# Attention of a gated block: the product of exponentials and values, with two heads of a pair in the same 128 columns

## The chip, the cores and the metric

One Trainium2 chip, one of its cores. The metric is the device time of one execution, in microseconds (us). The kernel before has a median of 249.39 us in three runs (248.76 to 249.5).

## The reference

x has 32 batch entries of 128 tokens with 128 features. The context has the same shape. All is float32.

```
x = x + tanh(g_xattn) * xattn(layernorm(x), ctx, ctx)     # 16 heads of 8 features
x = x + tanh(g_ffn)   * ffn(layernorm(x))                 # 128 -> 512 -> 128, ternary weights

xattn: q, k, v = x W_q, ctx W_k, ctx W_v  (per head)
       attn = softmax(q k^T / sqrt(8)),  out = concat(attn v) W_o^T + b_o
ffn:   gelu(x W1^T + b1) W2^T + b2
```

What matters here is `attn v`: per entry and head, a 128 x 128 matrix of exponentials times the 128 x 8 values. The kernel doesn't normalize the exponentials first. It multiplies them with the values and, in a further column, with ones. That column is the sum of the exponentials, and the result is divided by it after the product.

## The kernel before, in words

One batch entry is one step of a software pipeline. `period(T, n)` exists for each engine and is called for n = -8 to 32; the middle 18 periods (n = 5 to 22) are a hardware loop of three rounds with six periods each. In period n the engines work on several entries at once: projections of entry n + 7, scores of entry n + 2, exponentials of n and n - 1, the turn of the attention result of n - 2, the output projection of n - 3, and so on. The order of the instructions on each engine is written out by hand in these functions, and semaphores tie the engines together (`after(engine, semaphore, T, m)` waits until the step of entry m is done).

For an entry, TensorE does this:
- `scores` (L792) four times: bf16 scores, four heads at a time, in pS. VectorE takes the row maxima of them (L608), GpSimd splits these in three bf16 parts (L371 to L377), TensorE turns them (L869), ScalarE copies them (L488), and a DMA of SyncE writes them below the queries (L291).
- `keyed_scores` (L805) four times: the scores again, with keys on the partitions and the maxima subtracted, in pT. ScalarE takes the exponential and writes `probs` (L449), four units of four heads each, 128 partitions (keys) x 512.
- `probs_v` (L821) twice, b = 0 and 1: each is four matmuls, j = 0 to 3. The stationary operand is `va` of a pair of heads, [128 keys, 17]: 8 value columns of either head and a column of ones. The moving operand are the exponentials of the two heads of the pair, 2 x 128 columns from the units 2b and 2b + 1. The result goes to the partitions 32j to 32j + 16 of pO and to 256 of its 512 columns. Half of it is of no use: values of one head under exponentials of the other.
- ScalarE copies all of pO to oT (L539, 128 x 512), and `turn_o` (L836) turns the four blocks of 128 columns to pR, each shifted by 8 columns for the second head, so that the useful columns of each head lie at the same place of its 32.
- VectorE takes the reciprocals of the 16 sums (L672) and multiplies (L681) into `on`; TensorE turns `on` (L844) and projects it (L851).

V is projected (L899) and copied by ScalarE from pA to `va` (L525). The ones in `va` are written once at the start, by a memset of the whole tile on VectorE (L564).

After entry 24 GpSimd also splits the finished x2 in two float32r halves for the feed-forward part (`split_x2`, L420 and L422), and after the last entry the feed-forward part runs by itself (L919 to L951, on VectorE L735 to L748).

Of the kernel before, what the change touches and what calls it, by code (L numbers as in the profile page):

```python
# [29 lines left out]
P = 128  # L30
D = 128
B = 32
H = 16
DK = D // H
# [5 lines left out]
QUAD = 4  # L40
UNITS = H // QUAD
PAIRS = H // 2
VW = 2 * DK + 1
VLAG = 3
PRING = 3
FILL = 6
# [1 line left out]
LEAD, LAG = 7, 5  # L48
RING = 6
# [21 lines left out]
ALU = mybir.AluOpType  # L71
# [13 lines left out]
def live(T, m):  # L85

    return not isinstance(T, int) or 0 <= m < B
# [46 lines left out]
def build(nc, x, ctxT, W_attn, W_ffn, rows, out, part_dram):  # L134
    with ExitStack() as es:
        def sb(name, shape, dt=F32):
            return es.enter_context(nc.sbuf_tensor(name, shape, dt))
# [4 lines left out]
        def sem(name):  # L142
            return es.enter_context(nc.semaphore(name))
# [21 lines left out]
        ident = sb("ident", [P, P])  # L165
# [11 lines left out]
        rest = sb("rest", [P, 2, 2, P])  # L177
        qa = sb("qa", [P, RING, H, P], BF16)
        ka = sb("ka", [P, RING, H, P], BF16)
        va = sb("va", [P, RING, PAIRS, VW])  # L180
        nmax = sb("nmax", [P, 2, H])
        nrest = sb("nrest", [P, 2, 2, H])
        npart = sb("npart", [P, 2, P // H, H], BF16)
# [1 line left out]
        pairs = sb("pairs", [P, 2 * P])  # L185
        nT = sb("nT", [NPART * H, 2, P], BF16)
        probs = sb("probs", [P, 2, UNITS, QUAD * P])
        oT = sb("oT", [P, 2, 4 * P])
        rden = sb("rden", [P, 2, H])
        on = sb("on", [P, 2, D])  # L190
        onT = sb("onT", [D, 2, P])
# [12 lines left out]
        pO = ps("pO", [P, 4 * P])  # L204
        pR = ps("pR", [P, 4 * P])
# [4 lines left out]
        def proj_bank(T, m):  # L210

            return pB if isinstance(T, int) and m < FILL and m % 2 else pA
# [5 lines left out]
        def hidden_bank(g, c):  # L218
# [12 lines left out]
        ident_zero, ident_made, identb_made, consts_made = (  # L231
            sem("ident_zero"), sem("ident_made"), sem("identb_made"), sem("consts_made"))
        pool_pad, dve_pad, act_pad, pairs_made = sem("pool_pad"), sem("dve_pad"), sem("act_pad"), sem("pairs_made")
        va_made, pO_made = sem("va_made"), sem("pO_made")
        gates_made, gated_made, x_biased = sem("gates_made"), sem("gated_made"), sem("x_biased")
        wsum_made, wtotal_made, wstep, w_made = sem("wsum_made"), sem("wtotal_made"), sem("wstep"), sem("w_made")

# [6 lines left out]
        xh_made, rest_made, rden_made, on_made = sem("xh_made"), sem("rest_made"), sem("rden_made"), sem("on_made")  # L244
        x2_made, bn2_done, mv2_done, stats_made = sem("x2_made"), sem("bn2_done"), sem("mv2_done"), sem("stats_made")

        exped, max_copied, o_copied, on_copied = sem("exped"), sem("max_copied"), sem("o_copied"), sem("on_copied")
        xh_copied, v_copied, first_made, x2_kept, xh2_copied = (
            sem("xh_copied"), sem("v_copied"), sem("first_made"), sem("x2_kept"), sem("xh2_copied"))
# [180 lines left out]
        def _(act):  # L430
# [2 lines left out]
            act.dma_start(w_ffn[:, :], W_ffn).then_inc(w_in, 16)  # L433
            act.wait_ge(small_in, 16)
            act.activation(tgate[:, :], gate, ACT.Tanh).then_inc(gates_made, 1)
            act.wait_ge(va_made, 1)

            def pad(rows, slot, value):

# [27 lines left out]
            def period(T, n):  # L467
                exp(T, n - 1, 2)
                exp(T, n - 1, 3)

                if isinstance(T, int) and n == B:
                    gelu(0, [0])

                m = n + LEAD
                if live(T, m):

                    if live(T, n + 1):
                        after(act, max_turned, T, n + 1)
                    else:
                        after(act, xh_turned, T, m)  # L480
                    act.copy(xhT[:, m % 2], proj_bank(T, m)[:, 0:P]).then_inc(xh_copied, 1)  # L481

                m = n + 1
                if live(T, m):
                    s = m % 2
                    after(act, max_turned, T, m)
                    landed(act, max_loaded, T, m - 2)
                    act.copy(nT[:, s], pAb[0:NPART * H, 0:P]).then_inc(max_copied, 1)  # L488

                if isinstance(T, int) and n == -LEAD:  # L490
                    act.wait_ge(pairs_made, 1)
                    pad(ka, 3, pairs)
                if isinstance(T, int) and n == -3:
                    act.wait_ge(consts_made, 3)
                    pad(qa, 5, zeros)
                if isinstance(T, int) and n in (-2, -1):
                    pad(ka, n + 6, pairs)

                m = n - 3
                if live(T, m):  # L500
                    after(act, x2_made, T, m)
                    act.copy(xs[:, entry(T, m), :], x2[:, m % 2]).then_inc(x2_kept, 1)

                m = n - 5
                if live(T, m):
                    after(act, xh2_turned, T, m)
                    e = entry(T, m)
                    act.copy(x2T[:, bass.ds(e * P, P)], pB[:, 0:P]).then_inc(xh2_copied, 1)
                exp(T, n, 0)

                m = n + LEAD

                if live(T, m - VLAG):
                    after(act, v_projected, T, m - VLAG)
                if live(T, m):
                    if m < VLAG:
                        after(act, projected, T, m)
                    stored_before(act, T, m)
                    act.copy(parts[:, m % PRING, :, 0], proj_bank(T, m)[:, 0:2 * P].rearrange("p (w s) -> p w s", w=2)  # L519
                             ).then_inc(first_made, 1)  # L520

                m = n + LEAD - VLAG
                if live(T, m):
                    after(act, pv_done, T, m - RING, 2)
                    act.copy(va[:, m % RING, :, 0:2 * DK],  # L525
                             proj_bank(T, n + LEAD)[:, 2 * P:3 * P].rearrange("p (j w) -> p j w", j=PAIRS)).then_inc(v_copied, 1)

                m = n - 2
                if live(T, m):
                    after(act, on_turned, T, m)  # L530

                    act.copy(onT[:, m % 2], pB[:, 0:P]).then_inc(on_copied, 1)
                exp(T, n, 1)

                m = n - 1
                if live(T, m):
                    after(act, pv_done, T, m, 2)
                    after(act, o_turned, T, m - 2)
                    act.copy(oT[:, m % 2], pO[:, :]).then_inc(o_copied, 1)  # L539

            def stored_before(eng, T, m):

# [18 lines left out]

        @block.vector
        def _(dve):
            dve.memset(va[:, :, :, :], 1.0).then_inc(va_made, 1)  # L564
            dve.memset(pairs[:, :], TWO_ONES).then_inc(pairs_made, 1)
            dve.wait_ge(ident_made, 1)
            dve.tensor_copy(identb[:, :], ident[:, :]).then_inc(identb_made, 1)  # L567
# [71 lines left out]
            def period(T, n):  # L639
# [7 lines left out]
                k = n - 3  # L647
# [9 lines left out]
                m = n + LEAD + 1  # L657
# [8 lines left out]
                m = n - 2  # L666
                if live(T, m):
                    after(dve, o_turned, T, m)

                    den = pR[:, :].rearrange("p (b c) -> p b c", b=2)[:, :, 2 * DK:2 * P]  # L670
                    den = den.rearrange("p b (r c) -> p b r c", r=2)[:, :, :, 0:97:32]
                    dve.reciprocal(rden[:, m % 2].rearrange("p (b r j) -> p b r j", b=2, r=2), den  # L672
                                   ).then_inc(rden_made, 1)

                if live(T, k):
# [2 lines left out]
                if live(T, m):  # L678
                    after(dve, rden_made, T, m)

                    dve.tensor_tensor(on[:, m % 2].rearrange("p (h k) -> p h k", h=H),  # L681
                                      pR[:, :].rearrange("p (h c) -> p h c", h=H)[:, :, 0:DK],
                                      rden[:, m % 2].unsqueeze(2).to_broadcast([P, H, DK]), ALU.mult
                                      ).then_inc(on_made, 1)
                if live(T, k):
                    after(dve, bn2_done, T, k)
                if live(T, n + LEAD + 1):
# [4 lines left out]
                m = n + LEAD - 1  # L692
# [23 lines left out]
                m = n + LEAD  # L716
                if live(T, m):
                    s = m % 2
# [54 lines left out]
        def _(pe):  # L773
# [35 lines left out]
            def probs_v(T, n, b):  # L809

                if not live(T, n):
                    return
                after(pe, exped, T, n, UNITS, 2 * b + 2)
                if b == 0:
                    if isinstance(T, int) and n == 0:
                        pe.wait_ge(pO_made, 1)
                    after(pe, v_copied, T, n)
                    after(pe, o_copied, T, n - 1)
                for j in range(4):
                    pr = probs[:, n % 2, 2 * b:2 * b + 2, j * P:(j + 1) * P]  # L820
                    mm = pe.matmul(pO[32 * j:32 * j + VW, b * 2 * P:(b + 1) * 2 * P].rearrange("p (r s) -> p r s", r=2),  # L821
                                   va[:, n % RING, 4 * b + j], pr, start=True, stop=True)
                mm.then_inc(pv_done, 1)

            def turn_o(T, n):

                if not live(T, n):
                    return
                after(pe, o_copied, T, n)
                after(pe, on_made, T, n - 1)  # L830
                if isinstance(T, int) and n == 0:
                    pe.wait_ge(wstep, 1)
                for b in range(2):
                    for r in range(2):
                        at = b * 2 * P + r * (P - DK)
                        mm = pe.transpose(pR[:, at:at + P], oT[:, n % 2, (2 * b + r) * P:(2 * b + r + 1) * P], ident[:, :])  # L836
                mm.then_inc(o_turned, 1)

            def turn_on(T, n):
# [214 lines left out]
```

## Time and profile before

| | |
|---|---|
| median of three runs | 249.39 us (248.76 to 249.5) |
| the profiled execution | 248.89 us, span 247.1 us |
| TensorE matmul | busy 220.1 us, 89% of the span, 2244 instructions |
| VectorE | 206.7 us, 84% |
| ScalarE | 165.0 us, 67% |
| GpSimd | 145.3 us, 59% |
| L821, the product with the values | 512 matmul records, 40.1 us busy, 385 ns mean |
| L836, the turn of its result | 128 matmul records, 21.0 us busy, 287 ns mean |
| L539, copy pO to oT | 32, 19.6 us busy, 613 ns mean |

PE is TensorE's matmul, PEld its weight loads, DVE is VectorE, ACT is ScalarE, POOL is GpSimd, SP is SyncE. A duration of a matmul record holds the latency of the array, so the records of one engine overlap, and what one costs in a stream is the distance between starts. A float32 matmul is two records.

### The profile page before, as it was taken

The numbers are of one execution on the slowest core, as the hardware profiler recorded it, in microseconds if no ns is written. First come the engines' busy times: TensorE is split into PE (matmuls) and PEld (weight loads), VectorE is DVE, ScalarE is ACT, GpSimd is POOL, SyncE is SP. The second block draws the span as 40 slices with busy tenths as digits, with TensorE's granted clock in tenths as the row PEclk, the third lists the DMA queues.
The fourth block names the chain that finished last, engine by engine and source line by source line (L and its number), as shares of the span: only waits on it lengthen the run. The fifth ranks groups of instructions, "written<-read, shape, count | busy, mean of one in ns | idle before, by whom it ended". The sixth has DMA issues, their size and how long they took to land.

```text
span 247.1 us, 7604 instructions
## 1 busy us (share of the span) xinstructions
PE 220.1 (89%) x2244; PEld 157.0 (64%) x2246; DVE 206.7 (84%) x592; ACT 165.0 (67%) x431; POOL 145.3 (59%) x323
## 2 busy tenths in 40 slices
PE   5684989989999999999999999989989995989972
PEld 1353656767778777877778777856655562656741
DVE  4885687878989899899989998897774879999993
ACT  2442356767878878778878887867769863557631
POOL 7543577557777677776777678798843339230000
PEclk9998699999999999999999999999999997699997
DMA  4967776587646656556565566543000000012114
GB/s 120 324 163 196 215 200 190 174 222 184 178 123 199 185 172 169 175 177 170 155 196 155 172 184 173 170 144 102 2 6 5 0 3 0 25 39 66 42 44 127
DMA packets 41913, 33.02 MB, mean 134 GB/s; under 512 B 28384, under 2 KB 36448, under 8 KB 41888
## 3 DMA queue, kind: packets, MB, share of 16 engines
q1 hardware_dynamic: 41456, 31.86, 45.4%
q10 hardware_dynamic: 432, 0.86, 1.1%
q8 instruction: 12, 0.20, 0.4%
q14 instruction: 13, 0.11, 0.1%
HBM read 23.92 MB, written 8.39 MB: 131 GB/s over the span
## 4 chain that ended last, share of the span: by engine, by line
PE 26%; POOL 18%; issue 18%; DVE 15%; SPq 12%; DMA 5%; ACT 2%; POOLq 1%; DVEq 0%; ACTq 0%
SPq L315 6%; DVE hhi L735 6%; PE pO L821 5%; PE pS L792 4%; PE pT L805 4%; PE pR L836 3%; POOL parts L396 3%; DVE hlo L739 3%; POOL parts L408 3%; SPq L311 2%; POOL rstd L356 2%; DMA qa<-nT 2%; POOL xs L385 2%; DVE res L748 2%; POOL x2lo L422 2%
## 5 line engine op out<-in xcount | busy, mean ns | idle before, releaser
L608 DVE TENSOR_REDUCE nmax<-pS 128x4 f32<-128x512 f32 x128 | 87.3, 686 | 19.3 <-PE pS L792 17.6
L449 ACT ACTIVATE probs<-pT 128x512 f32<-128x512 f32 x128 | 77.5, 618 | 2.4 <-PE pT L805 1.9
L356 POOL TENSOR_TENSOR rstd<-ve,mhalf 128x1 f32<-128x1 f32 (+1 forms) x43 | 28.1, 654 | 56.6 <-DVE ve L628 55.6
L792 PE MATMUL pS<-ka,qa 96*128 96x128 bf16 x512 | 50.7, 224 | 3.5 <-DMA ka<-part_dram 3.0
L805 PE MATMUL pT<-qa,ka 128*128 128x128 bf16 x512 | 49.3, 220 | 1.9 <-DMA qa<-nT 1.7
L792 PEld LDWEIGHTS pS<-ka,qa 96*128 96x128 bf16 x512 | 33.8, 99 | 16.4 <-DVE nmax L608 7.7
L805 PEld LDWEIGHTS pT<-qa,ka 128*128 128x128 bf16 x512 | 37.2, 98 | 5.0 <-DMA qa<-nT 1.8
L821 PE MATMUL pO<-probs,va 128*17 128x256 f32 x512 | 40.1, 385 | 0.1
L739 DVE TENSOR_TENSOR hlo<-hT,hhi 128x512 fp32r<-128x512 f32 x32 | 26.0, 814 | 1.1
L481 ACT COPY xhT<-pA 128x128 f32<-128x128 f32 x29 | 7.7, 265 | 22.5 <-PE pA L869 21.4
L396 POOL TENSOR_TENSOR parts<-rest,zeros 128x256 bf16<-128x256 f32 x29 | 21.1, 728 | 1.5 <-DVE rest L722 1.5
L836 PEld LDWEIGHTS pR<-ident,oT 128*128 128x128 f32 x128 | 13.5, 141 | 13.3 <-issue 13.1
L836 PE MATMUL pR<-ident,oT 128*128 128x128 f32 x128 | 21.0, 287 | 0.0
L408 POOL TENSOR_TENSOR parts<-rest,parts 128x256 bf16<-128x256 f32 x29 | 19.5, 672 | 0.6
L539 ACT COPY oT<-pO 128x512 f32<-128x512 f32 x32 | 19.6, 613 | 0.0
L457 ACT ACTIVATE hT<-pS,w_ffn 128x512 f32<-128x512 f32 x16 | 10.9, 690 | 8.9 <-DVE hlo L739 4.7
L519 ACT CAST parts<-pA 128x256 bf16<-128x256 f32 x29 | 10.8, 372 | 8.8 <-PE pA L899 7.9
L403 POOL TENSOR_SCALAR xh<-x,negmean,rstd 128x128 f32<-128x128 f32 x32 | 15.2, 477 | 0.5
L735 DVE CAST hhi<-hT 128x512 fp32r<-128x512 f32 x32 | 15.2, 475 | 0.0
L385 POOL TENSOR_TENSOR xs<-xs,gated_b_o 128x128 f32 (+1 forms) x32 | 14.6, 455 | 0.0
L781 PE MATMUL pT<-zeros,identb 128*128 128x512 bf16 x34 | 12.2, 468 | 2.3 <-DVE identb L567 2.2
L851 PE MATMUL pB<-w_attn,onT 128*128 128x128 f32 x64 | 14.1, 302 | 0.0
(115 smaller groups left out, 469.3 us busy)
## 6 DMA issues: line engine op xcount, KB each, us to landing
qa<-part_dram SPq DMA_DIRECT2D x32, 288.0 KB
ka<-part_dram SPq DMA_DIRECT2D x96, 96.0 KB
part_dram<-parts SPq DMA_DIRECT2D x32, 192.0 KB, 2.9
ctx_sb<-ctxT SPq DMA_DIRECT2D x16, 128.0 KB, 3.4
out<-res SPq DMA_DIRECT2D x7, 256.0 KB, 2.2
xs<-x SPq DMA_DIRECT2D x2, 384.0 KB, 6.5
w_ffn<-W_ffn ACTq DMA_DIRECT2D x1, 514.5 KB, 6.8
qa<-nT SPq DMA_DIRECT2D x32, 12.0 KB
```

The costliest lines, as they stand in the source:

```text
L356: pool.tensor_tensor(rstd[:, s, which], ve[:, 1 - s, which], mhalf[:, which], ALU.pow).then_inc(rstd_made, 1)
L396: pool.tensor_tensor(parts[:, m % PRING, :, 1], rest[:, s], zeros[:, :].rearrange("p (w s) -> p w s", w=2), ALU.add).then_inc(mid_made, 1)
L408: pool.tensor_tensor(parts[:, m % PRING, :, 2], rest[:, s], parts[:, m % PRING, :, 1], ALU.subtract).then_inc(parts_made, 1)
L449: act.activation(probs[:, n % 2, u], pT[u % 2][:, :], ACT.Exp, scale=float(DK) ** -0.5).then_inc(exped, 1)
L539: act.copy(oT[:, m % 2], pO[:, :]).then_inc(o_copied, 1)
L608: dve.tensor_reduce(nmax[:, m % 2, u * QUAD:(u + 1) * QUAD], pS[u % 2][:, :].rearrange("p (h s) -> p h s", h=QUAD), AX.X, ALU.max, negate= ...
L735: dve.tensor_copy(hhi[:, g % 2, c], hT[:, c]).then_inc(h_high, 1)
L739: dve.tensor_tensor(hlo[:, g % 2, c], hT[:, c], hhi[:, g % 2, c].bitcast(F32), ALU.subtract).then_inc(h_split, 1)
L792: mm = pe.matmul(pS[u % 2][:, j * P:(j + 1) * P], qa[0:MROW, n % RING, h], ka[0:MROW, n % RING, h], start=True, stop=True)
L805: mm = pe.matmul(pT[u % 2][:, j * P:(j + 1) * P], ka[:, n % RING, h], qa[:, n % RING, h], start=True, stop=True)
L821: mm = pe.matmul(pO[32 * j:32 * j + VW, b * 2 * P:(b + 1) * 2 * P].rearrange("p (r s) -> p r s", r=2), va[:, n % RING, 4 * b + j], pr, sta ...
L836: mm = pe.transpose(pR[:, at:at + P], oT[:, n % 2, (2 * b + r) * P:(2 * b + r + 1) * P], ident[:, :])
```

## The change

A pair's two heads are accumulated into the same 128 columns of pO. Each of the two has a stationary operand of 18 columns of its own: for the first head values, zeros, one, zero; for the second zeros, values, zero, one. Both are windows of 18 in a row of 52 elements in `va`. Of each pair the first matmul starts the sum and the second adds to it. The loop over the two heads is the outer one, over the four strips of partitions the inner one. pO then holds 256 useful columns; 256 are copied to oT, and turn_o has two transposes without a shift. The order of the heads in the weights of q, k and v is changed on the host. `va` gets zeros and ones from four memsets at the start.

```diff
-            dve.memset(va[:, :, :, :], 1.0).then_inc(va_made, 1)
+            dve.memset(va[:, :, :, 0, :], 0.0).then_inc(va_zero, 1)
+            dve.memset(va[:, :, :, 1, 0:DK + 2], 0.0).then_inc(va_zero, 1)
+            dve.wait_ge(va_zero, 2)
+            dve.memset(va[:, :, :, 0, 2 * DK:2 * DK + 1], 1.0).then_inc(va_made, 1)
+            dve.memset(va[:, :, :, 1, DK + 1:DK + 2], 1.0).then_inc(va_made, 1)
...
-                    act.copy(va[:, m % RING, :, 0:2 * DK],
-                             proj_bank(T, n + LEAD)[:, 2 * P:3 * P].rearrange("p (j w) -> p j w", j=PAIRS)).then_inc(v_copied, 1)
+                    act.copy(va[:, m % RING, :, :, 0:DK],
+                             proj_bank(T, n + LEAD)[:, 2 * P:3 * P].rearrange("p (j r k) -> p j r k", j=PAIRS, r=2)
+                             ).then_inc(v_copied, 1)
...
-                    act.copy(oT[:, m % 2], pO[:, :]).then_inc(o_copied, 1)
+                    act.copy(oT[:, m % 2], pO[:, 0:2 * P]).then_inc(o_copied, 1)
...
-                    den = pR[:, :].rearrange("p (b c) -> p b c", b=2)[:, :, 2 * DK:2 * P]
-                    den = den.rearrange("p b (r c) -> p b r c", r=2)[:, :, :, 0:97:32]
-                    dve.reciprocal(rden[:, m % 2].rearrange("p (b r j) -> p b r j", b=2, r=2), den
+                    turned = pR[:, 0:2 * P].rearrange("p (q c) -> p q c", q=PAIRS)
+                    dve.reciprocal(rden[:, m % 2].rearrange("p (q r) -> p q r", q=PAIRS), turned[:, :, 2 * DK:VW]
...
-                for j in range(4):
-                    pr = probs[:, n % 2, 2 * b:2 * b + 2, j * P:(j + 1) * P]
-                    mm = pe.matmul(pO[32 * j:32 * j + VW, b * 2 * P:(b + 1) * 2 * P].rearrange("p (r s) -> p r s", r=2),
-                                   va[:, n % RING, 4 * b + j], pr, start=True, stop=True)
+                for r in range(2):
+                    for j in range(4):
+                        pair = va[:, n % RING, 4 * b + j].rearrange("p r w -> p (r w)")
+                        mm = pe.matmul(pO[32 * j:32 * j + VW, b * P:(b + 1) * P], pair[:, r * VW:(r + 1) * VW],
+                                       probs[:, n % 2, 2 * b + r, j * P:(j + 1) * P], start=(r == 0), stop=(r == 1))
...
-                    for r in range(2):
-                        at = b * 2 * P + r * (P - DK)
-                        mm = pe.transpose(pR[:, at:at + P], oT[:, n % 2, (2 * b + r) * P:(2 * b + r + 1) * P], ident[:, :])
+                    mm = pe.transpose(pR[:, b * P:(b + 1) * P], oT[:, n % 2, b * P:(b + 1) * P], ident[:, :])
```

## Rows read from the trace of the kernel before

**Rows 1.** The page: busy time with share and instructions; granted TensorE clock in 40 slices.

```profile
PE 220.1 (89%) x2244; PEld 157.0 (64%) x2246; DVE 206.7 (84%) x592; ACT 165.0 (67%) x431; POOL 145.3 (59%) x323
...
PEclk9998699999999999999999999999999997699997
```

**Rows 2.** Busy time by stage: us, busy of each engine (instructions), clock, DMA, GB/s.

```profile
61.00:156.00 95.00, 94.95 (x1214) 73.54 (x1207) 85.19 (x282) 76.23 (x227) 71.03 (x171) 1.00 0.61 172
156.00:182.00 26.00, 23.92 (x306) 16.64 (x304) 21.35 (x65) 19.09 (x52) 19.82 (x44) 1.00 0.32 92
182.00:197.00 15.00, 14.10 (x136) 8.80 (x133) 9.84 (x37) 13.00 (x30) 6.18 (x12) 1.00 0.01 2
```

**Rows 3.** Chain of waits, one period: start, us, engine, tile, line.

```profile
65.00 0.22 PE pA L892 x2
...
65.78 0.56 PE pO L821 x8
...
68.18 0.59 PE pR L836 x4
68.77 0.11 PE pA L879
...
70.78 0.32 PE pO L821
```

**Rows 4.** L821 alone in short stretches: us, busy PE, busy PEld (instructions).

```profile
121.30:121.34 0.04, 0.04 (x4) 0.04 (x8) 1.00 0.72 285
...
121.53:121.56 0.03, 0.03 (x8) 0.00 (x0) 1.00 0.23 51
```

**Rows 5.** Timeline of TensorE's weight loads: start, us, line, tiles, idle time before.

```profile
121.30 0.13 PEld L821 LDWEIGHTS pO<-probs,va 128*17 128x17 f32 x8
121.86 0.23 PEld L792 LDWEIGHTS pS<-ka,qa 96*128 96x128 bf16 x4 [0.42 <-DVE nmax L608]
...
123.70 0.43 PEld L836 LDWEIGHTS pR<-ident,oT 128*128 128x128 f32 x4 [0.42 <-issue]
```

**Rows 6.** Waits, 60 to 156 us: total us, times, longest.

```profile
PEld pR L836 <- issue: 8.0, 19, 0.4
...
DVE nmax L608 <- PE pS L792: 7.8, 18, 0.7
...
ACT xhT L481 <- PE pA L869: 13.6, 19, 0.8
...
POOL rstd L356 <- DVE ve L628: 20.4, 19, 1.5
```

**Rows 7.** Chain of waits behind 158 us.

```profile
166.22 1.25 POOL x2lo L422
```

**Rows 8.** Two of ScalarE's instructions: ns min/median/max.

```profile
L539 ACT COPY oT<-pO x32: 593/620/622, 40.5 to 194.8; 128x512 f32<-128x512 f32 x32
...
L519 ACT CAST parts<-pA x29: 372/372/373, 8.3 to 156.1; 128x256 bf16<-128x256 f32 x29
```

**Rows 9.** Timeline of SyncE's queue, one period.

```profile
111.39 0.80 SPq L311 DMA_DIRECT2D qa<-part_dram  x1
112.23 2.03 SPq L315 DMA_DIRECT2D ka<-part_dram  x3
114.48 0.36 SPq L275 DMA_DIRECT2D ctx_sb<-ctxT  x1
114.89 0.80 SPq L291 DMA_DIRECT2D qa<-nT  x1
115.98 0.38 SPq L296 DMA_DIRECT2D part_dram<-parts  x1
```

**Rows 10.** Timeline of VectorE at the start.

```profile
0.98 0.74 DVE L564 MEMSET va<- 128x816 f32 x1 [0.98 <-PEq L1044]
1.72 0.27 DVE L565 MEMSET pairs<- 128x256 f32 x1
...
4.00 0.29 DVE L663 BATCH_NORM_STATS2 st<-xs 128x6 f32<-128x128 f32 x1 [1.89 <-DMA xs<-x]
```

More of the change, by code:

```diff
@@ L42 @@
 PAIRS = H // 2
-VW = 2 * DK + 1
+VW = 2 * (DK + 1)
+VSTEP = VW + DK
 VLAG = 3
@@ L179, in build @@
         ka = sb("ka", [P, RING, H, P], BF16)
-        va = sb("va", [P, RING, PAIRS, VW])
+        va = sb("va", [P, RING, PAIRS, 2, VSTEP])
         nmax = sb("nmax", [P, 2, H])
@@ L187, in build @@
         probs = sb("probs", [P, 2, UNITS, QUAD * P])
-        oT = sb("oT", [P, 2, 4 * P])
+        oT = sb("oT", [P, 2, 2 * P])
         rden = sb("rden", [P, 2, H])
@@ L233, in build @@
         pool_pad, dve_pad, act_pad, pairs_made = sem("pool_pad"), sem("dve_pad"), sem("act_pad"), sem("pairs_made")
-        va_made, pO_made = sem("va_made"), sem("pO_made")
+        va_zero, va_made, pO_made = sem("va_zero"), sem("va_made"), sem("pO_made")
         gates_made, gated_made, x_biased = sem("gates_made"), sem("gated_made"), sem("x_biased")
@@ L435, in _ @@
             act.activation(tgate[:, :], gate, ACT.Tanh).then_inc(gates_made, 1)
-            act.wait_ge(va_made, 1)
+            act.wait_ge(va_made, 2)
             def pad(rows, slot, value):
@@ L679, in period @@
                     after(dve, rden_made, T, m)
[L681 to L684, printed above, removed]
+                    dve.tensor_tensor(on[:, m % 2].rearrange("p (q r k) -> p q r k", q=PAIRS, r=2),
+                                      turned[:, :, 0:2 * DK].rearrange("p q (r k) -> p q r k", r=2),
+                                      rden[:, m % 2].rearrange("p (q r) -> p q r", q=PAIRS).unsqueeze(3)
+                                      .to_broadcast([P, PAIRS, 2, DK]), ALU.mult).then_inc(on_made, 1)
                 if live(T, k):
@@ L1028 @@
     a = {k: np.asarray(v) for k, v in inputs.items()}
-    W_attn = [a["L0_xattn_W_" + w].transpose(1, 2, 0).reshape(D, D) for w in "qk"]
-    W_attn.append(a["L0_xattn_W_v"].reshape(2, 2, 4, D, DK).transpose(3, 0, 2, 1, 4).reshape(D, D))
+    W_attn = [a["L0_xattn_W_" + w].reshape(2, 4, 2, D, DK).transpose(3, 4, 0, 2, 1).reshape(D, D) for w in "qk"]
+    W_attn.append(a["L0_xattn_W_v"].transpose(1, 0, 2).reshape(D, D))
     W_attn.append(a["L0_xattn_W_o"].T)
```

## The prediction

> **What bounds the kernel now.** I read the page's busy shares first: TensorE is busy for 89% of the span and runs at the full granted clock in almost every slice [rows 1]. A share is an average, so I cut the span into stages [rows 2]. From 61 to 156 us TensorE shows 94.95 us of work in 95.00, VectorE 85.19, ScalarE 76.23 and GpSimd 71.03: the stage in which the attention of one batch entry after the other is computed is bound by TensorE and by nothing else. The chain of waits says the same where it runs through this stage: from 65.78 to 70.78, one period of the schedule, it holds only TensorE pieces, one behind the other, and repeats at exactly 5.00 us [rows 3]. The wait list of that stage counts 19 turns of pR, so the stage is 19 periods long [rows 6]. Behind it lies another stage: from 156 to 182 the chain is on GpSimd, which splits x2, the longer half of it in 1.25 us per period [rows 7], and TensorE has idle time (23.92 of 26.00) [rows 2]. From 182 to 197 ScalarE is the fullest (13.00 of 15.00), TensorE near it (14.10, though these records overlap). From 197 on there is only the feed-forward part, in which no line of this change runs. So the question is what the change does to TensorE's 5.00 us, times 19, and a little in the last entries.
>
> **What TensorE does at the changed places.** Two pieces per period are the product of exponentials and values (L821), 0.56 us each in the chain, and one is the turn of its result (L836), 0.59 us [rows 3]. A float32 matmul shows as two matmul instructions, so the four matmuls of one L821 block are 8 records. They go to four strips of 32 columns of the array, and they run side by side: eight weight loads and four matmuls lie within 0.04 us of 121.30, and the next four matmuls start from 121.53 on [rows 4]. One round of four strips over 256 moving columns so takes 0.22 to 0.23 us. Then the array has to empty: the weight load of the next full-width product starts at 121.86 after 0.42 us in which no weight load ran, and the same 0.42 us stands ahead of the turn of pR at 123.70 [rows 5]. I read the block as 0.23 (first round to second) + 0.33 (second round to the next weight load) = 0.56.
>
> **What is removed.** turn_o issues two transposes in place of four. Among other full-width work one float32 transpose takes 0.11 us (L879 at 68.77) [rows 3]; the 0.59 us of L836 are the emptying of the strips ahead of it and four of these. Two fewer: 2 x 0.11 = 0.22 us less per period. ScalarE's copy pO to oT takes 620 ns for 512 columns; the cast of 256 columns from PSUM takes 372 ns [rows 8]. I take that: 0.25 us less per entry on ScalarE. In the 19 periods it is hidden (ScalarE waits 13.6 us in 19 waits for pA alone) [rows 6], so it counts only at the end.
>
> **What is added.** Each block of L821 has eight matmuls of 128 moving columns in place of four of 256: 16 matmul records for 8 and 16 weight loads for 8. The columns that stream through a strip are the same. What I have to price is the number of rounds: four rounds of 128 columns in place of two of 256. The trace doesn't show a strip with more than two rounds. The bounds of one short round: from below, the full-width float32 matmul of 128 columns, 0.11 us (0.22 for two) [rows 3], which is also half of the 0.22 to 0.23. From above, a weight load that can't start before the strip's matmul has streamed: 0.11 plus one weight load, of which all eight together span 0.13 us with 0.04 between their first and last start, so 0.09 to 0.10 each [rows 5]: 0.205. I take 0.12: the round of 256 is about 0.01 longer than twice the 0.107 that streaming takes at the full-width rate, I charge that 0.01 to each round, and all eight weight loads of the old block had started while the first matmuls ran [rows 4], so a load ahead of its turn is what this trace shows. The new block: three steps of 0.12 to the last round, then 0.33 less the 0.11 by which the last round is shorter: 0.36 + 0.22 = 0.58 against 0.56 (0.556 before rounding, so I count +0.03). Two blocks: +0.06 us per period. With 0.11 it is 0, with 0.205 it is +0.56. One more weight column (18 for 17) I count at nothing.
>
> The rule in the Trainium skill that speaks against the change stands in "TensorE: Matmul & The Clock Gate", section "Part 3: Packing small matmuls": a weight load runs beside matmuls in flight only when it goes to other rows of the array. All weights of L821 use all 128 rows, so by that rule every further weight load would be exposed. The trace disagrees for the second load of a strip (the eight loads of [rows 4]). For the third and fourth no row here shows it. By the rule the sum would come out as that of rival (b) below, 256 us.
>
> **The period.** 5.00 - 0.22 + 0.06 = 4.84 us, if nothing else is late at 4.84. VectorE waits for the scores 18 times, 7.8 us in total, 0.43 each; GpSimd 20.4 us in 19 waits, over 1 us each [rows 6]; both have more than the 0.16 to give. The DMA queue of SyncE is the nearest: from 111.39 it issues 0.80, 2.03, 0.36, 0.80 and 0.38 us of transfers, which with the gaps fills a period; the 0.38 of the store of parts starts 0.29 us after the transfer before it ends, because it waits for GpSimd's parts [rows 9]. That is 4.7 without the wait, and the context load (0.36) comes in every second period only. 4.84 fits, with little to spare. On VectorE, reciprocal and multiply read the same 16 and 128 elements as before; v's copy on ScalarE moves the same 128 columns. No queue gets a new wait: the same semaphores guard the same steps.
>
> **The sum.** 19 periods x 0.16 = 3.0 us. The GpSimd-bound periods behind them gain nothing, they only start earlier. In the last three entries (182 to 197) ScalarE is nearly full, three copies x 0.25 = 0.75 us, against which TensorE's longer blocks stand; half of it, 0.4 us. At the start VectorE fills va with four memsets of 1248, 480, 48 and 48 elements in place of one of 816. From 738 ns for 816 and 272 for 256 elements [rows 10] the rate is 0.83 ns per element and 0.06 us for each: 1.10 + 0.46 + 0.10 + 0.10 = 1.76, so 1.0 us more, and VectorE idles 1.89 us for x just behind [rows 10]. Hidden; without that cover it would cost 1.0. But the bfloat16 identity, on which TensorE's warming matmuls wait, comes 1.0 us later, too, and the first high-clock stretch could start later; I put 0 there and 0.4 into the range. Profiled execution: 248.89 us, of which 247.1 are the span and 1.8 lie around it; 248.89 - 3.4 = 245.5. The median of the runs is 0.5 above the profiled one, so 246.0.
>
> **Rivals.** (a) Another engine takes over above 4.84. SyncE's queue is the candidate, since its sum with the context load is 4.7 and parts, GpSimd and its transfers are tied to it in turn; if the period stays at 4.95, the gain is 19 x 0.05 + 0.4 = 1.4 us: 248.0. Against it: its waits are longer than what is asked for. (b) Slower: in a strip the third and fourth weight load don't run beside the matmul ahead of them. A round is then 0.205, a block 3 x 0.205 + 0.22 = 0.835, the period 5.00 - 0.22 + 2 x 0.28 = 5.34, and 19 x 0.34 = 6.5 us plus some 0.5 in the other periods: 256. The side turns where a round takes 0.147 (0.22 = 2 x (3 x 0.147 + 0.22 - 0.55)). For it: four strips of three or more rounds were never seen here, and the instruction count doubles. Against it: the loads of [rows 4], and full-width streams such as L892, where loads keep up with 0.11 us. (c) Half of that: rounds near 0.147, because starts of 16 pairs in four strips get in each other's way; no change, 249.0.
>
> **How the numbers follow.** Forecast 0.70, (a) 0.12, (b) 0.13, (c) 0.05. The forecast's own range: rounds of 0.11 give 19 x 0.22 + 0.4 = 4.6 us, 244.8; rounds of 0.14 give 19 x 0.04 + 0.4 = 1.2, 248.2, though I hold over 0.13 unlikely (247.0). The range that is to hold 8 in 10 runs from 244.6 to 248.3: it takes in (a), and leaves (b), (c) and the ends of the forecast out. A change under 0.3% (0.75 us) can't be told from none here. Faster 0.70 + 0.11 = 0.81, within it 0.06, slower 0.13.
>
> **What would show it.** Right: the chain of waits through 65 to 110 us repeats at 4.84; L836 two matmuls per period; L821 16 records per block in four rounds, 0.12 apart; from the last round to the next weight load 0.22; the stage from 156 on starts 3 us earlier and has the same length. Wrong: rounds of 0.2 us (b), TensorE idle ahead of the scores or ahead of a DMA's landing (a), or a first stage that is longer by the 1.0 us of memsets.

## The result, and the profile after

The changed kernel takes 242.36 us (median of four runs, 241.56 to 243.48) against 249.29 us: a ratio of 0.972, 95% interval 0.968 to 0.976. The changed kernel was run again twice, in other sessions: 243.54 and 243.18 us, against 248.67 and 249.48 us of the kernel before in the same sessions, ratios of 0.977 (0.969 to 0.986) and 0.977 (0.972 to 0.983). Some sets hold one or a few executions in a slower state of the chip; the ratios leave these out, the medians don't. Faster was forecast, and it is; but 246.0 was predicted and the range ended at 244.6. The gain is 6.9 us in the first comparison and, by the ratio, 5.7 us in each of the two others, where 3.4 were expected. The profiled execution took 242.14 us, with a span of 240.3 us.

The page of the changed kernel: part 1, and from part 5 the line of the product (L827 answers to L821 of before).

```profile
PE 213.0 (89%) x2694; PEld 164.3 (68%) x2694; DVE 209.1 (87%) x595; ACT 161.2 (67%) x431; POOL 145.9 (61%) x323
...
L827 PE MATMUL pO<-probs,va 128*18 128x128 f32 x1024 | 40.5, 276 | 0.0
```

TensorE shows 450 matmul records more than before [rows 1] and is busy 7 us less. The product's records doubled to 1024; what they cost is read from starts, not from the busy time. The chain of waits shows one period, as [rows 3] did:

```profile
65.74 0.56 PE pO L827 x16
66.30 0.37 PE pR L840 x2
66.67 0.11 PE pA L883
...
68.69 0.56 PE pO L827 x16
69.25 0.33 PE pS L797 x4
...
70.53 0.54 PE pO L827 x13
```

From 65.74 to 70.53 is a period of 4.79 us; the chain is again nothing but TensorE. The turn is 0.37 for 0.59 (a float32 transpose is one record, not two, so x2 are two transposes), and the blocks are 0.56 as before although each is 16 records. Now the product's records alone, in short stretches of the block that begins at 70.46 (us, busy PE, busy PEld with the instructions that overlap the stretch; the answer to [rows 4]):

```profile
70.45:70.50 0.05, 0.04 (x4) 0.04 (x8) 1.00 0.45 102
70.50:70.58 0.08, 0.08 (x4) 0.08 (x8) 1.00 0.49 109
70.58:70.61 0.03, 0.03 (x8) 0.03 (x6) 1.00 0.38 85
70.61:70.69 0.08, 0.08 (x8) 0.08 (x4) 1.00 0.20 42
70.69:70.72 0.03, 0.03 (x12) 0.03 (x6) 1.00 0.53 154
70.72:70.80 0.08, 0.08 (x12) 0.08 (x4) 1.00 0.49 170
70.80:70.83 0.03, 0.03 (x12) 0.01 (x2) 1.00 2.47 290
```

Four matmul records start by 70.50, the next four between 70.58 and 70.61, then four between 70.69 and 70.72 and the last four between 70.80 and 70.83 (x12 there, because the first round's records have ended). Two sets of weight loads (x8) lie at the start; the third begins 0.002 us behind the second round's matmuls and the fourth 0.002 behind the third's, so each runs beside matmuls. From its first matmul to its last the block has 0.360 us: 0.020 of stagger, a first step of 0.122 and two of 0.109. These steps are the same in all 38 blocks of the middle stage, within 0.002. A step of 0.109 is also the distance between the starts of two float32 transposes at full width (71.190 and 71.299 just behind this block). The next full-width load starts 0.201 after the last matmul, so a block is 0.562 long, against 0.556. In the kernel before, the one step of a block is 0.228, which is 2 x 0.109 and 0.010 more: the extra 0.01 belongs to the first step of a block, and not to every round.

The page's rule that was weighed in the prediction (the Trainium skill, "TensorE: Matmul & The Clock Gate", section "Part 3: Packing small matmuls": a weight load overlaps only when it goes to other rows) isn't borne out here: all 16 loads of a block use the same 128 rows and none adds time that the starts show: the steps that have a load beside them are the same 0.109 us.

The stages again, cut at the weight load for the turn of `on` of entries 3, 22 and 31, first the kernel before, then the changed one (us, busy PE, PEld, DVE, ACT, POOL, then clock, DMA, GB/s):

```profile
60.45:156.03 95.58, 95.53 (x1219) 73.84 (x1217) 85.77 (x285) 76.67 (x228) 71.03 (x171) 1.00 0.60 172
156.03:197.61 41.58, 38.60 (x438) 25.60 (x435) 31.73 (x102) 32.59 (x83) 26.43 (x57) 1.00 0.20 58
```

```profile
58.71:150.45 91.74, 91.72 (x1486) 78.10 (x1483) 86.23 (x285) 74.57 (x228) 71.35 (x172) 1.00 0.64 179
150.45:190.68 40.23, 36.50 (x556) 27.20 (x553) 31.94 (x102) 31.16 (x83) 26.68 (x58) 1.00 0.24 63
```

The span is shorter by 6.8 us: 1.74 ahead of entry 3's turn, 3.84 in the 19 periods, 1.35 behind them, and -0.1 in the feed-forward part.

### The profile page after: what moved, and what is told of

Same layout as the page of the kernel before. It is cut to its first block, busy times and chain, and to the rows that moved or that the text cites. A ratio compares the mean times of both kernels' runs of the same rounds, so it can differ in the third digit from the quotient of the medians.

```text
span 240.3 us, 8505 instructions
## 1 busy us (share of the span) xinstructions
PE 213.0 (89%) x2694; PEld 164.3 (68%) x2694; DVE 209.1 (87%) x595; ACT 161.2 (67%) x431; POOL 145.9 (61%) x323
## 4 chain that ended last, share of the span: by engine, by line
PE 28%; POOL 18%; issue 17%; DVE 17%; DMA 8%; SPq 8%; ACT 1%; POOLq 1%; DVEq 0%
PE pO L827 7%; DVE hhi L740 6%; PE pT L810 5%; PE pS L797 5%; SPq L316 4%; DMA part_dram<-parts 3%; DVE hlo L744 3%; POOL parts L397 3%; POOL parts L409 2%; POOL rstd L357 2%; PE pR L840 2%; DMA ctx_sb<-ctxT 2%; POOL xs L386 2%; DMA qa<-nT 2%; DVE res L753 2%
## 5 line engine op out<-in xcount | busy, mean ns | idle before, releaser
L450 ACT ACTIVATE probs<-pT 128x512 f32<-128x512 f32 x128 | 76.7, 605 | 5.1 <-PE pT L810 1.2
L827 PE MATMUL pO<-probs,va 128*18 128x128 f32 x1024 | 40.5, 276 | 0.0
L810 PEld LDWEIGHTS pT<-qa,ka 128*128 128x128 bf16 x512 | 36.5, 98 | 3.5 <-DMA qa<-nT 1.1
L827 PEld LDWEIGHTS pO<-probs,va 128*18 128x18 f32 x1024 | 22.5, 97 | 7.6 <-issue 0.4
L744 DVE TENSOR_TENSOR hlo<-hT,hhi 128x512 fp32r<-128x512 f32 x32 | 25.5, 797 | 1.1
L740 DVE CAST hhi<-hT 128x512 fp32r<-128x512 f32 x32 | 15.9, 496 | 0.0
L727 DVE TENSOR_TENSOR rest<-pA,parts 128x256 f32<-128x256 f32 x29 | 12.2, 421 | 2.4 <-ACT va L526 2.4
L895 PE MATMUL pA<-xhT,w_attn 128*128 128x128 f32 x58 | 13.0, 305 | 1.5 <-DMA ctx_sb<-ctxT 1.1
```

The source lines that it names most:

```text
L450: act.activation(probs[:, n % 2, u], pT[u % 2][:, :], ACT.Exp, scale=float(DK) ** -0.5).then_inc(exped, 1)
L740: dve.tensor_copy(hhi[:, g % 2, c], hT[:, c]).then_inc(h_high, 1)
L744: dve.tensor_tensor(hlo[:, g % 2, c], hT[:, c], hhi[:, g % 2, c].bitcast(F32), ALU.subtract).then_inc(h_split, 1)
L810: mm = pe.matmul(pT[u % 2][:, j * P:(j + 1) * P], ka[:, n % RING, h], qa[:, n % RING, h], start=True, stop=True)
L827: mm = pe.matmul(pO[32 * j:32 * j + VW, b * P:(b + 1) * P], pair[:, r * VW:(r + 1) * VW], probs[:, n % 2, 2 * b + r, j * P:(j + 1) * P], s ...
```

## The experiments

The position of those three turns was read from every trace, so that one table serves all runs (us; "period" is the usual one in the middle stage; the ratios below are against the kernel before):

```
kernel                 entry 3 at   to entry 22   period   to entry 31   median
before                      60.4         95.6      5.00         41.6      249.3
before, second trace        59.6         95.8      5.00         41.6      248.8
split only                  60.1         95.9      5.01         41.6      249.0
late start                  60.5         95.3      5.00         41.6      249.2
four turns                  61.2         95.3      5.01         41.1      248.1
ScalarE longer              61.6         91.8      4.79         40.5      244.7
strip loop outside          60.8         92.4      4.83         40.4      244.0
changed                     58.7         91.7      4.79         40.2      242.4
changed, second trace       60.1         92.1      4.79         40.2      243.5
changed, third trace        60.0         91.7      4.79         40.2      243.2
pair merged, at turn_on     60.3         99.7      5.19         39.5      250.6
pair merged, in the middle  61.4        107.2      5.62         43.9      264.8
```

**Split only.** On the kernel before:

```diff
-                for j in range(4):
-                    pr = probs[:, n % 2, 2 * b:2 * b + 2, j * P:(j + 1) * P]
-                    mm = pe.matmul(... 256 columns ..., va[:, n % RING, 4 * b + j], pr, start=True, stop=True)
+                for r in range(2):
+                    for j in range(4):
+                        at = (2 * b + r) * P
+                        mm = pe.matmul(pO[32 * j:32 * j + VW, at:at + P], va[:, n % RING, 4 * b + j],
+                                       probs[:, n % 2, 2 * b + r, j * P:(j + 1) * P], start=True, stop=True)
```

> The kernel before with only its L821 matmuls cut in two: eight of 128 moving columns, the head of the pair in the outer loop, each to its own 128 columns of pO; 17 weight columns, four transposes and the full copy stay. Theory 1 (a further round in a strip costs 0.113 us, its weight loads are hidden): a block takes 0.562 us in place of 0.556, the period 5.01 us, total 249.3 + 0.3 = 249.6. Rival (the accumulation into the same columns and the 18-column weights are what lets the rounds follow closely, or the smaller loads of pO): a block is longer than 0.60 us, period 5.10 or more, total over 251.

Measured: ratio 0.995 (0.988 to 1.003), median 248.97. The chain of waits has the block at 16 records in the same 0.56 us, next to the four turns in 0.59:

```profile
72.46 0.56 PE pO L822 x16
73.03 0.59 PE pR L837 x4
```

The period is 5.01. Cutting the matmuls costs 0.006 us a block by itself (starts 0.121, 0.109 and 0.109 apart here, too); accumulation and zero-padded weights have no part in that.

**Four turns.** The changed kernel with the removed transposes back:

```diff
-                for b in range(2):
-                    mm = pe.transpose(pR[:, b * P:(b + 1) * P], oT[:, n % 2, b * P:(b + 1) * P], ident[:, :])
+                for i in (2, 3, 0, 1):
+                    b = i % 2
+                    mm = pe.transpose(pR[:, i * P:(i + 1) * P], oT[:, n % 2, b * P:(b + 1) * P], ident[:, :])
```

> The changed kernel with turn_o at four transposes again; the two added ones turn the same oT columns to the unused half of pR, ahead of the useful ones. Theory 1 (the gain is the two transposes on TensorE, everywhere where TensorE sets the period, behind 156 us too): the period in the middle is 5.01, the periods with the x2 split 4.88 again, total 242.4 + 19 x 0.22 + 4 x 0.21 = 247.4, and 248.5 to 249 if the first entries are set by them too. Rival (the part behind 156 us is bound by GpSimd, and gained by something else): its periods stay at 4.67.

Measured: 248.11 us, ratio 0.993 (0.986 to 1.000): two instructions per entry take back 4.6 to 5.8 us by the medians, and 4.0 to 4.4 us between the turns of entries 3 and 31, against the three traces of the changed kernel. The turn in the chain is 0.59 again:

```profile
73.34 0.56 PE pO L827 x16
73.91 0.59 PE pR L841 x4
```

The middle period is 5.01 and those with the x2 split are 4.89 again. The rival falls: these periods weren't GpSimd's. GpSimd's reciprocal roots in that stage, with the idle time ahead of each, first before, then changed, then with four turns:

```profile
172.36 0.55 POOL L356 TENSOR_TENSOR rstd<-ve,mhalf 128x1 f32<-128x1 f32 x1 [0.49 <-DVE ve L628]
177.24 0.55 POOL L356 TENSOR_TENSOR rstd<-ve,mhalf 128x1 f32<-128x1 f32 x1 [0.50 <-DVE ve L628]
```

```profile
166.58 0.55 POOL L357 TENSOR_TENSOR rstd<-ve,mhalf 128x1 f32<-128x1 f32 x1 [0.28 <-DVE ve L634]
171.25 0.55 POOL L357 TENSOR_TENSOR rstd<-ve,mhalf 128x1 f32<-128x1 f32 x1 [0.27 <-DVE ve L634]
```

```profile
172.77 0.55 POOL L357 TENSOR_TENSOR rstd<-ve,mhalf 128x1 f32<-128x1 f32 x1 [0.51 <-DVE ve L634]
```

GpSimd waited 0.49 and 0.50 us for VectorE's statistics, which stand behind the row maxima, and these behind TensorE's scores. The changed kernel shortens that wait by 0.21 to 0.23, which is what the period loses. With four turns the wait is 0.51 again. No engine is full in these periods (TensorE is busy for 13.39 of 14.60 us, GpSimd for 10.63), and TensorE waits for VectorE as VectorE does for TensorE. By these rows the period is set by a loop over both, and a shorter TensorE part shortens it. The kernel before, 166.8 to 181.4 us (total us, times, longest):

```profile
DVE nmax L608 <- PE pS L792: 3.6, 6, 0.8
...
PE pB L844 <- DVE on L681: 1.2, 3, 0.5
```

The two periods ahead of them are another case. Over these GpSimd goes from one root to the root of two periods later in 10.51 us before and after (156.98 to 167.49, 151.40 to 161.91), without waiting for one between; there it does bind, and the turns of `on` of entries 22 and 24 are 10.50 us apart in both kernels.

**ScalarE longer.** The changed kernel with the saved ScalarE time spent again:

```diff
+                    act.copy(spare[:, :], pO[:, 0:96])
                     act.copy(oT[:, m % 2], pO[:, 0:2 * P]).then_inc(o_copied, 1)
```

> The changed kernel with one more ScalarE instruction ahead of the copy pO to oT (96 columns of pO to an unused tile), 0.2 to 0.25 us: the ScalarE time that the shorter copy saves is taken back. Theory 1 (ScalarE's saving counts for little): middle period 4.79, total 242.4 + 0 to 0.5. Rival (the shorter copy gave a good part of the gain, in the last entries and in the first): total 243.5 or more, or the turns of the first four entries later than at 43.8, 48.6, 53.8 and 58.8 us.

Measured: 244.72 us (four runs from 241.73 to 246.66), ratio 0.975 (0.965 to 0.985). The added copy takes 0.27 us and the one behind it 0.43 for 0.40, so 0.29 us were spent where the change had saved 0.22 (0.62 to 0.40). The middle period stays at 4.79; the stage from entry 22 to 31 is 40.55 for 40.23. So the shorter copy is worth at most 0.3 us there. By the total and by the first turns the rival's signs are met (244.7 for 243.5; the first turn at 45.8 for 43.8), but the trace has another reason. Between 38.7 and 42.0 us it shows the lower of TensorE's two clock levels (the first line is the stretch with a granted clock of 0.50 behind the instruction counts), and the chain runs over TensorE there. The same block takes 0.99 us in place of 0.56:

```profile
38.70:42.00 3.30, 3.30 (x33) 2.65 (x30) 1.36 (x4) 1.64 (x4) 1.26 (x5) 0.50 0.66 189
```

```profile
41.17 0.99 PE pO L829 x16
...
43.16 0.56 PE pO L829 x16
```

The seven pieces of the chain from 38.46 to 42.16 take 3.7 us, and the same pieces at the full clock about 2.0. The 1.7 us between them cover the difference to the changed kernel's second and third trace (61.6 against 60.1 and 60.0). No trace of the changed kernel shows the lower level at that place. Whether the longer copy had a part in the clock's fall can't be told from one trace.

**Late start.** The kernel before with the changed kernel's longer start:

```diff
+            dve.memset(idle[:, :], 1.0)
             dve.memset(va[:, :, :, :], 1.0).then_inc(va_made, 1)
```

> The kernel before with one memset of 1150 elements on VectorE ahead of that of va, so that its start is as late as the changed kernel's (about 1.0 us). Theory S (the 1.7 us that the changed kernel is ahead when on of entry 3 is turned came from the other start, which moves the first DMAs against each other): on of entry 3 is turned at 58.8 in place of 60.45, total 247.6. Theory P (they came from TensorE's shorter work in the first periods): 60.4, total 249.3. Theory J (the first 60 us differ by such amounts from execution to execution): the time lies anywhere between, and does not show in the medians of several runs.

Measured: 249.16 us, ratio 0.996 (0.989 to 1.003), entry 3 at 60.5. The later start neither costs nor gives anything that can be seen, and theory S falls. It is later by more than was put: TensorE's first warming matmul starts at 4.22 us in this run and at 4.23 in the changed kernel, against 2.21 before, because the bfloat16 identity that it waits for comes 1.2 to 1.3 us later and its cast takes 0.95 to 1.00 us in place of 0.19. Even these 2.0 us stay hidden.

**Strip loop outside.** The changed kernel with `for j in range(4)` outside and `for r in range(2)` inside.

> The changed kernel with the two loops of probs_v exchanged: the four strips are the outer loop, the two heads of the pair the inner one, so that the four matmul instructions of one strip follow each other in program order. Theory 1 (TensorE takes matmuls of a strip that is free ahead of those that wait for their own strip): four rounds of 0.113 us as before, period 4.79, total 242.4. Rival (instructions go in program order, and it is the outer loop over the heads that lets the strips run side by side): starts within a block lie further apart, up to a block of 1.0 us or more, period over 5.2, total over 250.

Measured: 243.95 us, ratio 0.980 (0.972 to 0.987). Blocks are 0.583 in place of 0.562:

```profile
72.70 0.58 PE pO L827 x16
73.28 0.37 PE pR L840 x2
```

So it isn't the program order that lets the strips run side by side. With the strips outside, the first four matmul records of a block start within 0.04 us, 0.013 apart (0.02 and 0.007 apart in the changed kernel), and the rounds follow at the same distance. In program order the first four records all belong to one strip. The records don't name their strip, so that others are taken ahead is concluded from these starts. It isn't quite free: the wider stagger is the 0.02 us per block, 0.04 per period. The rival falls, theory 1 holds with that addition.

**Before and changed again.**

> The kernel before, unchanged, for a second trace of it. Theory J (the DMA-bound start differs by some tenths to 1 us from execution to execution): on of entry 3 is turned anywhere from 59.5 to 61.5 us, the rounds of the loop that took 5.44 and 5.16 us here take other times, and the middle period is again 5.00. Rival (the start repeats to 0.1 us): 60.45 again.

> The changed kernel, unchanged, for a second trace. Theory J: on of entry 3 is turned anywhere from 58.5 to 61 us, middle period 4.79, total 241.5 to 244. Rival (the start repeats, and 1.7 us of the gain are made there by the change): 58.8 again, total 242.4.

Measured: 248.83 us (ten runs, 247.79 to 252.05) for before, 243.54 us (four runs, 242.90 to 247.27) for the changed kernel; a third trace of the changed kernel had this expectation:

> The changed kernel, unchanged, on the same chip as the run with the merged pair, for its third trace. Middle period 4.79, on of entry 31 turned 40.2 us after that of entry 22, total 241.5 to 244; the time of entry 3's turn between 58.5 and 61.5 us.

and gave 243.18 us, entry 3 at 60.0. All steady periods repeat to 0.01 us. What doesn't repeat are the start and the rounds of the hardware loop (the period across the second boundary is 5.44 and 5.43 in the two traces of before, 5.08, 5.38 and 5.05 in those of the changed kernel). The last long transfer in the chain of the start differs in its length or in what it carries, first before, then the changed kernel's first trace, then its second:

```profile
53.78 5.20 DMA qa<-nT
```

```profile
47.61 4.54 DMA qa<-nT
```

```profile
48.49 5.21 DMA xs<-x
```

The granted clock differs in the start as well: TensorE is at its lower level from 22.7 to 29.5 us in the first trace of before, for 6.8 us, for 3.4 us in its second, and for 6.8, 10.2 and 6.8 us in the three of the changed kernel. Over the five traces with a period of 5.00 or 5.01, entry 3 is turned at 60.4 us in the mean (59.6 to 61.2); over the five with 4.79 or 4.83, at 60.2 (58.7 to 61.6). The 1.74 us of the first comparison lie within this spread; a gain of the change in the start can't be seen.

**The pair merged.** TensorE changes from full width to strips and back twice per period. Moving the first block next to the second saves one change:

```diff
                 keyed_scores(T, n - 1, 3)
-                probs_v(T, n - 1, 0)
                 turn_o(T, n - 2)
...
                     turn_on(T, n - 2)
+                    probs_v(T, n - 1, 0)
                     probs_v(T, n - 1, 1)
```

> The changed kernel with the first block (b = 0) of the product moved from behind keyed_scores(n - 1, 3) to right ahead of the second block of the same entry, so that TensorE changes between full width and strips once per period in place of twice. Theory 1 (each change costs 0.094 us before and behind the block, the period is TensorE's): period 4.79 - 0.19 = 4.60, total 242.4 - 19 x 0.19 - 0.8 = 238. Rival (VectorE, with 0.2 us to 0.3 us of slack per period left, or a wait on the exponentials takes over): period 4.7 or more, total 240.5 or more.

Measured: 250.62 us, ratio 1.004 (1.000 to 1.008), so the whole gain of the change is lost. The pair takes 1.00 us where two blocks take 1.12, and the periods with the x2 split fall to 4.40 from 4.67. But in the middle stage the periods are 5.13 and 5.24. The timeline shows who is late (start, us, engine, line, idle time before):

```profile
71.17 1.07 PE L827 MATMUL pO<-probs,va 128*18 128x128 f32 x32
...
72.18 0.40 PE L797 MATMUL pS<-ka,qa 96*128 96x128 bf16 x4
...
72.61 0.69 DVE L614 TENSOR_REDUCE nmax<-pS 128x4 f32<-128x512 f32 x1 [0.59 <-POOL npart L372]
...
74.59 0.30 PE L864 MATMUL pB<-ident,xh 128*128 128x128 f32 x1 [0.34 <-DVE x L660]
```

TensorE gives VectorE no scores for over 1 us while it computes the pair; the scores of unit 0 come at 72.18, the row maxima start at 72.61, and the reader should take the releaser's name with care, since the scores themselves ended just ahead. 2 us later TensorE waits for x, which VectorE makes behind these maxima. The total and the period are the rival's, and the rows speak for its first half, VectorE; they show the order of the waits, and no run takes the one wait away by itself. A second place for the pair, between `keyed_scores(T, n, 0)` and `scores(T, n + 2, 3)`:

> Both blocks of the product again next to each other, as in the run before, but placed between keyed_scores(n, 0) and scores(n + 2, 3), where VectorE has the row maxima of unit 2, rden, the statistics and on to do (1.45 us) before it needs the scores of unit 3. Theory 1 (the merged pair saves 0.19 us of TensorE per period, and was slower behind turn_on because VectorE stood 0.6 us without scores of unit 0 there): middle period 4.60 to 4.70, periods with the x2 split 4.4 to 4.5, total 238 to 240 where the changed kernel has 242 to 243.5. Rival (a pair of blocks of 1.0 us stops some other engine wherever it stands): period 4.9 or more, total over 244.

Measured: 264.75 us, ratio 1.061 (1.056 to 1.067), period 5.6.

```profile
93.37 1.07 PE L827 MATMUL pO<-probs,va 128*18 128x128 f32 x32
...
94.81 0.69 DVE L614 TENSOR_REDUCE nmax<-pS 128x4 f32<-128x512 f32 x1 [0.85 <-PE pS L797]
...
95.61 0.37 ACT L520 CAST parts<-pA 128x256 bf16<-128x256 f32 x1 [1.46 <-PE pA L903]
```

I had counted 1.45 us of VectorE work ahead of the scores of unit 3. It ends 0.85 us too early, and the projections, which now stand behind the pair, let ScalarE wait 1.46. The rival holds in both places: the pair itself is 0.12 us shorter than two blocks, but the waits that it makes on the other engines cost more than that. No other place was tried.

## Why the prediction missed, point by point

- **What bounds the middle stage**: right. TensorE sets it before and after; the steady ones of the 19 periods shrank from 5.00 to 4.79, and nothing else was late at that. SyncE's queue (rival a) held nothing up at 4.79.
- **The removed transposes**: right, 0.22 us; the four-turns run gives back 0.22 per period.
- **The added rounds**: the mechanism was right, the term was mis-sized. I took 0.12 for each of three steps and +0.03 for a block; measured are 0.122, 0.109 and 0.109, and +0.006. The 0.01 by which a step of 256 columns is longer than two full-width ones is paid once, at the first step of a block, with rounds of 128 columns as with rounds of 256; I had charged it to every round. With the rounding up that makes the period 4.79 for 4.84, and 3.84 us in the 19 periods for the 3.0 of the sum.
- **"The GpSimd-bound periods behind them gain nothing"**: this step failed. The chain ran over GpSimd [rows 7], and I took that for a bound, without reading that GpSimd waited 0.49 us ahead of its roots. In the two periods up to entry 24 it does bind, and 10.50 us stayed 10.50. The three behind them fell from 4.88 to 4.67, together 0.6 us for the 0 of the sum.
- **The last entries**: 0.7 us were gained where I had put 0.4. The whole stage behind entry 22 gave 1.35 us: 0.86 by the transposes (41.09 with four turns, 40.23 without), at most 0.3 by the shorter copy, 0.2 or more not attributed. I had taken 0.25 us for what a copy saves and let it alone count; it saves 0.22, and it was the smaller part.
- **The start**: the memsets took 1.76 us as worked out and stayed hidden; the late-start run confirms it. The warming matmuls came 2.0 us later, not 1.0. And I let the start count for 0 to 0.4 us, and it is not that steady in any kernel: two traces of the changed kernel are 1.4 us apart at entry 3. The first comparison had 1.74 us from there, and by luck on the side of the gain.
- **Rival (b)**, exposed weight loads: no. **Rival (c)**: no.

The part of the traces that repeats is 3.84 + 1.35 = 5.2 us, against 3.4. It would have given 244.2, still outside the range. The low end of the range had room for the mis-sized round, but only 0.4 us for everything behind the middle stage, where 1.35 came, and nothing for a start that differs by 1 us and more between executions.

## What to carry to other kernels

A chain of waits that runs over an engine doesn't make it the bound: look at the idle time ahead of its instructions in that stage, and if it waits, follow who releases it; here a saving of 0.22 us there showed up as 0.21. On a bound engine count instructions that lie in a row at their distance between starts, and find out whether the pieces of a moving operand still hide the weight loads; here pieces of 128 columns did, and smaller ones weren't tried. An engine at its bound may still not be worth relieving by a longer run of one kind of work: the merged pair saved 0.12 us on TensorE and lost more in the waits of the engines that it kept without input. Before a change is credited or blamed for what happens in the start, take a second trace of the same kernel and look at the granted clock there; here two traces of one program differed by 1.4 us.

## What the runs showed of the hardware that I had not expected

- Four strips of 32 columns run rounds of 128 moving columns (float32) 0.109 us apart, and 0.122 from the first to the second, four rounds or eight in a row (0.797 us from first to last start for the eight of the merged pair, stagger included), with 18-column weight loads from all 128 rows hidden.
- With the strips in the outer loop the block still runs its rounds side by side. So TensorE seems to take a free strip's matmuls ahead of earlier ones that wait (the first of the fourth strip has twelve matmul records ahead of it in program order). The order with the strips inside is 0.02 us per block better.
- The change between full width and strips costs 0.09 to 0.10 us on either side of a block. Behind it the next weight load starts 0.201 us after the last round of 128 columns and 0.308 after one of 256, which is 0.09 more than one and two steps of 0.109. Ahead of it a block's first matmul starts 0.149 us after a bfloat16 matmul whose own distance is 0.056, and 0.209 after a float32 transpose. Behind the block it is the same for bfloat16 scores and float32 transposes, and it stayed the same when the number of rounds doubled.
